# Scoring, placing and sending three of four batch elements inside attention, with expert blocks of 128 rows

**Trace summary.** How to read it: one execution, slowest core, us unless ns; L and a number is a source line. 1 busy time by engine, 2 the same in 40 slices (tenths; PEclk the granted TensorE clock), 3 DMA queues, 4 the chain that set the end, 5 groups by cost and what they waited for, 6 DMA issues and landing times. The chain is left out here.

```text
span 2345.5 us, 35228 instructions
## 1 busy us (share of the span) xinstructions
PE 1718.4 (73%) x11162; PEld 1027.3 (44%) x11162; DVE 1522.2 (65%) x4516; ACT 1185.3 (51%) x2601; POOL 708.7 (30%) x930
## 2 busy tenths in 40 slices
PE   2579999999677766657533345999999994986790
PEld 1223333333367645546422122343434333976680
DVE  5648688887232787777777845788888825244332
ACT  2147587877444544535422121777777762444340
POOL 2013132322261452441333210223232214244533
PEclk9559599999678878878866665899999965998995
DMA  2482112120065422323100003030313001765571
GB/s 77 88 189 36 29 24 42 24 32 1 1 184 162 143 86 74 111 72 118 56 12 9 0 10 48 18 46 20 46 21 45 8 1 56 230 183 167 162 223 38
DMA packets 138705, 169.51 MB, mean 72 GB/s; under 512 B 18034, under 2 KB 110748, under 8 KB 138524
## 3 DMA queue, kind: packets, MB, share of 16 engines
q1 hardware_dynamic: 92248, 131.97, 22.8%
q10 hardware_dynamic: 38084, 18.52, 2.7%
q0 software_dynamic: 8192, 16.79, 2.3%
HBM read 103.75 MB, written 38.81 MB: 61 GB/s over the span
## 5 line engine op out<-in xcount | busy, mean ns | idle before, releaser
L532 ACT ACTIVATE f_pt<-ps 128x512 f32<-128x512 f32 (+3 forms) x1536 | 659.4, 502 | 321.9 <-PE ps L485 314.0
L575 DVE CUSTOM_DVE_ANT_0 f_junk<-ps,sb_mask 128x256 bf16<-128x256 f32 (+3 forms) x1024 | 451.3, 486 | 140.2 <-PE ps L456 136.7
L485 PE MATMUL ps<-f_qt,f_ka 32*128 32x512 f32 (+3 forms) x1536 | 460.5, 471 | 32.9 <-ACT f_pt L532 31.4
L456 PE MATMUL ps<-f_ka,f_qs 32*128 32x512 f32 (+3 forms) x1536 | 358.7, 475 | 70.9 <-DMA f_ka<-f_raw 40.4
L956 PE MATMUL ps<-f_experts_wb,f_experts_h 128*128 128x128 f32 x1920 | 266.5, 298 | 136.2 <-DVE f_experts_yb L1266 136.2
L499 PE MATMUL ps<-f_pt,f_va 128*9 128x512 f32 (+3 forms) x3072 | 359.3, 544 | 0.1
L581 DVE TENSOR_REDUCE f_partial<-ps 128x2 f32<-128x1024 f32 x256 | 309.5, 1219 | 32.8 <-PE ps L456 30.9
L956 PEld LDWEIGHTS ps<-f_experts_wb,f_experts_h 128*128 128x128 f32 x1920 | 253.6, 212 | 150.5 <-issue 145.4
L485 PEld LDWEIGHTS ps<-f_qt,f_ka 32*128 32x128 f32 x1536 | 214.1, 198 | 238.4 <-ACT f_pt L532 200.5
L1063 ACT ACTIVATE f_experts_h<-ps,f_experts_wb 128x256 f32<-128x256 f32 x480 | 194.5, 472 | 214.3 <-PE ps L946 212.8
L456 PEld LDWEIGHTS ps<-f_ka,f_qs 32*128 32x128 f32 x1536 | 155.7, 200 | 312.8 <-DVE f_partial L581 80.2
(11 more groups left out here) (168 smaller groups left out, 2117.9 us busy)
## 6 DMA issues: line engine op xcount, KB each, us to landing
f_experts_wb<-weights SPq DMA_DIRECT2D x120, 578.0 KB, 4.0
f_experts_xb<-rows_in SPq DMA_DIRECT2D x120, 128.0 KB, 4.0
rows_out<-f_experts_yb ACTq DMA_DIRECT2D x120, 128.0 KB, 3.4
f_qs<-f_hi SPq DMA_DIRECT2D x256, 32.0 KB
f_ka<-f_hi SPq DMA_DIRECT2D x256, 32.0 KB
rows_in<-sb_mask SPq DMA_DIRECT2D x4, 1920.0 KB
f_xt<-sb_ft SPq DMA_DIRECT2D x8, 512.0 KB, 2.9
f_qs<-f_raw SPq DMA_DIRECT2D x128, 32.0 KB
```

The costliest lines, as they stand in the source:

```text
L456: last = nc.tensor.matmul(ps[:, c0:c0 + kk1 - kk0], qs[strip(h), g, i * P:(i + 1) * P], ka[strip(h), g, kk0:kk1], start=True, stop=True)
L485: nc.tensor.matmul(bank(bank_at(it, a), width), ka[strip(h), g, j * P:(j + 1) * P], qt[strip(h), n % 2, c0:c0 + width], start=True, stop=T ...
L532: nc.scalar.activation(pt[:, slot(n, it.x), head_of(it, a), 0:width], bank(bank_at(it, a), width), ACT.Exp, scale=SCALE).then_inc(bank_don ...
L575: last = nc.vector.tensor_tensor_reduce(junk[:, it.du % 2, a, 0:width], ps[:, at + a * BANK:at + a * BANK + width], mask[:, BANK - width:B ...
```

**Starting point.**

| | us |
|---|---|
| median of three runs | 2338.1 |
| the profiled execution's own time | 2347.52 |
| its span | 2345.5 |
| TensorE busy (matmuls) | 1718.4 (73%) |
| VectorE busy | 1522.2 (65%) |
| ScalarE busy | 1185.3 (51%) |
| GpSimd busy | 708.7 (30%) |
| attention of the first half-layer ends near | 616 |
| attention of the second half-layer ends near | 1936 |
| mean granted TensorE clock | 0.825 |

**Computes.**

```python
def _L0_ffn_ref(x, ...):                      # 16 heads of 8, E = 8 experts, K = 2, F = 512
    q, k, v = heads of x @ w_qkv
    scores = jnp.where(causal, q @ k.T / jnp.sqrt(hd), lowest)
    o = (softmax(scores) @ v).reshape(b, s, d) @ w_o
    h = layernorm(x + o, g1, b1)
    probs = softmax(h @ wg)
    topv, topi = jax.lax.top_k(probs, K)
    topv = topv / topv.sum(-1, keepdims=True)
    w = (topv[..., None] * one_hot(topi, E)).sum(-2)
    h1 = gelu(einsum('bsd,edf->ebsf', h, w1) + bb1)
    y = einsum('ebsf,efd->ebsd', h1, w2) + bb2
    return layernorm(h + einsum('ebsd,bse->bsd', y, w), g2, b2)

def _L0_attn_ref(q_x, ...):                   # linear attention, fq = elu(q) + 1, fk = elu(k) + 1, then an MLP
    attn = (fq @ (fk.T @ v)) / (fq @ fk.sum + 1e-6)
    x = q_x + attn @ wo + bo
    return x + gelu(ln(x) @ fc_w + fc_b) @ proj_w + proj_b

x = x + 0.5 * _L0_ffn_ref(_layernorm(x), ...)
x = x + _L0_attn_ref(_layernorm(x), ...)
x = x + 0.5 * _L0_ffn_ref(_layernorm(x), ...)
```

**Patch.** The fronts of batch elements 0 to 2 become items of attention's order: transposes of `o` (`FT`), product with `w_o` (`FP`), root (`FS`), norm (`FN`), transposes (`FZ`), logits (`FL`), gain and shift (`FH`), exponential (`FE`), choice (`FC`), ranks and places (`FR`) and the sends (`FD`, two per item) are put at places of `STEP` two to four groups after the element's own last one. They use attention's PSUM units and banks. Element 3 is still done in the experts stage, in step 0, beside the blocks of element 0. Blocks have 128 rows in place of 256, so that a batch element has 16 + 7 = 23 blocks in place of 8 + 7 = 15, with 3 places of one bank for the up product in place of 2 of two, and 2 banks for the down product in place of 1; 7 places for rows, 6 for weights and 4 for results in place of 4, 4 and 3. The rest of the diff moves helper functions and buffers out of the experts stage, with one exponential for both quads of an element, and norms written to `o` in place of a buffer `zf`.

```diff
...
-ROWS = 256
+ROWS = 128
...
-BANKS_OF = {"ST": 2, "P": 1, "V": 1}
-UNIT_KINDS = ("S", "MT", "OT")
+BANKS_OF = {"ST": 2, "P": 1, "V": 1, "FT": 1, "FZ": 1}
+UNIT_KINDS = ("S", "MT", "OT", "FP", "FL", "FR")
+
+
+
+
+FRONT = [
+    (2, 12, "FT", 0), (2, 24, "FT", 1), (2, 38, "FP", 0), (2, 56, "FS", 0),
+    (3, 2, "FN", 0), (3, 12, "FZ", 0), (3, 20, "FZ", 1), (3, 26, "FH", 0), (3, 40, "FH", 1), (3, 34, "FL", 0),
+    (3, 44, "FE", 0), (3, 56, "FC", 0), (4, 0, "FR", 0),
+    *((4, 8 + 7 * t, "FD", t) for t in range(8)),
+]
+PLACED_IN_ATTENTION = B - 1
...
-        for d, kind, x, y in STEP:
+        for place_, (d, kind, x, y) in enumerate(STEP):
+            for after, at, front_kind, i in FRONT:
+                b = (n - after + 1) // NG - 1
+                if at == place_ and (n - after + 1) % NG == 0 and 0 <= b < PLACED_IN_ATTENTION:
+                    order.append((b, front_kind, i, 0))
...
+        X_PLACES, T_PLACES, W_PLACES, Y_PLACES = (7, 3, 6, 4) if ROWS == P else (4, 3, 4, 3)
+        X_AHEAD = X_PLACES - 4 if ROWS == P else 2
+        UP_PLACES, DOWN_BANKS = (3, 2) if ROWS == P else (2, 1)
+        UP_BANKS = FC * ROWS // BANK
...
+        def shift_rows(pool, m):
+            nc.gpsimd.tensor_tensor(four(o, m), four(o, m), wide(rows[:, 0, :]), ALU.mult).then_inc(s["h_gained"], 1)
+            done(pool, "h_gained", m)
+            nc.gpsimd.tensor_tensor(four(o, m), four(o, m), wide(rows[:, 1, :]), ALU.add).then_inc(s["h_ready"], 1)
+
+        def send(pool, g, t):
+
+            T = g * TILES_OF + t
+            if t % 4 == 0:
+                done(pool, "placed", g)
+                done(pool, "h_ready", T // 4)
+            for i in range(2):
+                nc.gpsimd.indirect_dma_start(rows_in[g][:, :], bass.IndirectOffsetOnAxis(ap=place[:, T, i:i + 1], axis=0),
+                                             o[:, T, :], None).then_inc(s[f"sent{g}"], 16)
...
+        def choose(dve, g):
+            done(dve, "ex_ready", g)
+            for t in range(TILES_OF):
+                nc.vector.max(top[:, t, :], ex[:, t, :])
+            dve.drain()
+            nc.vector.memset(top[:, :, 2:8], -1.0)
+            nc.vector.tensor_tensor(total[:, :], top[:, :, 0], top[:, :, 1], ALU.add)
+            dve.drain()
+            for t in range(TILES_OF):
+                nc.vector.match_replace(rest[:, t, :], top[:, t, :], ex[:, t, :], -1.0)
+            nc.vector.reciprocal(total[:, :], total[:, :])
+            dve.drain()
+            nc.vector.tensor_scalar(chosen[:, :, :], rest[:, :, :], 0.0, None, ALU.is_lt).then_inc(s["chosen"], 1)
+            nc.vector.tensor_tensor(share[:, :, :], ex[:, :, :], each(total[:, :]), ALU.mult)
+            dve.drain()
+
+        def rank(at):
+
+            c1 = TILES_OF * E
+            nc.tensor.matmul(ps[:, at:at + c1], earlier[:, :], chosen[:, :, :], start=True, stop=False)
+            for t in range(TILES_OF - 1):
+                nc.tensor.matmul(ps[:, at + (t + 1) * E:at + c1].rearrange("p (t e) -> p t e", e=E), all_ones[:, :],
+                                 chosen[:, t:t + 1, :].to_broadcast([P, TILES_OF - 1 - t, E]),
+                                 start=False, stop=t == TILES_OF - 2)
+            return nc.tensor.matmul(ps[:, at + c1:at + 2 * c1], all_ones[:, :], chosen[:, :, :], start=True, stop=True)
...
+        def place_rows(dve, g, at, emptied):
+            c1 = TILES_OF * E
+            nc.vector.tensor_reduce(count[:, :], ps[:, at + c1:at + 2 * c1].rearrange("p (t e) -> p e t", e=E), AX.X, ALU.add)
+            nc.vector.tensor_tensor(share[:, :, :], share[:, :, :], chosen[:, :, :], ALU.mult)
+            dve.drain()
...
+                        elif it.kind == "FT":
+                            m = 2 * n + it.x
+                            pe.wait_ge(normed, n + 1)
+                            pe.wait_ge(bank_done, it.eu - EXP_BANKS + 1)
+                            turn(bank_at(it), lambda t: o[:, 4 * m + t, :]).then_inc(bank_full, 1)
+                        elif it.kind == "FP":
+                            pe.wait_ge(bank_done, FRONT_BANK[n, "FT", 1] + 1)
+                            for q in range(2):
+                                for t in range(4):
+                                    c0 = unit_at(it) + q * BANK + t * P
+                                    last = nc.tensor.matmul(ps[:, c0:c0 + P], otf[:, q, t * P:(t + 1) * P], w_o_s[:, :],
+                                                            start=True, stop=True)
+                            last.then_inc(unit_full, 1)
+                        elif it.kind == "FZ":
+                            m = 2 * n + it.x
+                            done(pe, "norm4", m)
+                            pe.wait_ge(bank_done, it.eu - EXP_BANKS + 1)
+                            turn(bank_at(it), lambda t: o[:, 4 * m + t, :]).then_inc(bank_full, 1)
+                        elif it.kind == "FL":
+                            pe.wait_ge(bank_done, FRONT_BANK[n, "FZ", 1] + 1)
+                            for t in range(TILES_OF):
+                                c0 = unit_at(it) + t * E
+                                last = nc.tensor.matmul(ps[:, c0:c0 + E], htf[:, t // 4, t % 4 * P:(t % 4 + 1) * P], wg_s[:, :],
+                                                        start=True, stop=True)
+                            last.then_inc(unit_full, 1)
+                        elif it.kind == "FR":
+                            done(pe, "chosen", n)
+                            rank(unit_at(it)).then_inc(unit_full, 1)
...
+                        elif it.kind == "FT":
+                            act.wait_ge(bank_full, it.eu + 1)
+                            if n:
+                                act.wait_ge(unit_full, FRONT_UNIT[n - 1, "FP"] + 1)
+                            nc.scalar.activation(otf[:, it.x, :], bank(bank_at(it)), ACT.Copy).then_inc(bank_done, 1)
+                        elif it.kind == "FS":
+                            for m in (2 * n, 2 * n + 1):
+                                deviations(act, m, 4)
+                        elif it.kind == "FZ":
+                            act.wait_ge(bank_full, it.eu + 1)
+                            if n:
+                                act.wait_ge(unit_full, FRONT_UNIT[n - 1, "FL"] + 1)
+                            gain, shift = fcols[:, E * FC:E * FC + 1], fcols[:, E * FC + 1:E * FC + 2]
+                            nc.scalar.activation(htf[:, it.x, :], bank(bank_at(it)), ACT.Identity, bias=shift,
+                                                 scale=gain).then_inc(bank_done, 1)
+                        elif it.kind == "FE":
+                            emptied(act, FRONT_UNIT[n, "FL"])
+                            nc.scalar.activation(ex[:, :, :], ex[:, :, :], ACT.Exp).then_inc(s["ex_ready"], 1)
...
+                        if it.kind == "FN":
+                            for m in (2 * n, 2 * n + 1):
+                                normalise_rows(dve, m)
+                        if it.kind == "FC":
+                            choose(dve, n)
...
+                        elif it.kind == "FP":
+                            for q in range(2):
+                                m = 2 * n + q
+                                last = nc.vector.tensor_tensor(four(xn, m), four(xn, m), quad((at // BANK) + q), ALU.add)
+                            last.then_inc(unit_done[it.du % 2], 1)
+                            dve.drain()
+                            for m in (2 * n, 2 * n + 1):
+                                moments(dve, lambda t: xn[:, 4 * m + t, :], m, 4)
+                        elif it.kind == "FL":
+                            logits = ps[:, at:at + TILES_OF * E].rearrange("p (t e) -> p t e", e=E)
+                            nc.vector.tensor_reduce(peak[:, :], logits, AX.X, ALU.max)
+                            dve.drain()
+                            nc.vector.tensor_tensor(ex[:, :, :], logits, each(peak[:, :]), ALU.subtract).then_inc(unit_done[it.du % 2], 1)
+                        elif it.kind == "FR":
+                            place_rows(dve, n, at, unit_done[it.du % 2])
...
+                        elif it.kind == "FH":
+                            pool.wait_ge(bank_full, FRONT_BANK[it.n, "FZ", it.x] + 1)
+                            shift_rows(pool, 2 * it.n + it.x)
+                        elif it.kind == "FD":
+                            if (it.n, it.x) == (0, 0):
+                                pool.wait_ge(s_fill, 16 * FILLS)
+                            send(pool, it.n, it.x)
...
-            FRONT_STEP = [-2, -1, 2, 4]
             A, BB, C = QUADS_OF, QUADS_OF + 1, QUADS_OF + 2
             SPAN = 13 if linear else QUADS_OF * LAST
             KA = 0 if linear else 4
-            STEPS = range(FRONT_STEP[0], QUAD + (C if linear else A))
-            X_PLACES, T_PLACES, W_PLACES, Y_PLACES = (7, 3, 6, 3) if ROWS == P else (4, 3, 4, 3)
-            X_AHEAD = X_PLACES - 4 if ROWS == P else 2
```

(132 more changed lines are left out.)

208 lines of the change are left out of this document (50 added, 158 removed).

**Outcome.** The kernel now needs 3.3% more time.

The changed kernel took 2409.6 us (median, 2401.24 to 2422.87), beside 2333.8 us for the kernel before in the same comparison: a ratio of 1.033, 95% interval 1.026 to 1.040. The forecast was 2243 us. The profiled execution has a span of 2404.9 us, against 2345.5 before.

A forecast was written before the change was run, and what follows sets the result against it. TensorE was taken to bound attention, blocks the second half-layer's experts, VectorE and linear attention the first's. Standalone fronts, second and first half-layer gains, then attention's added cost: 2338 - 98 - 44 - 25 + 72 = 2243 us, between 2175 and 2300.

The forecast's parts named there:

- 12 us for a front in attention: Attention stages: each of six fronts taken in was to delay attention by 12 us, 72 us in all.
- 88 us of slack: Second attention stage: VectorE was taken to have 88 us of slack in 430, its in-order queue delaying part of each front.
- priced the front at full clock: Attention stages: each front was to cost 17 us of VectorE and about 7 us of TensorE at full clock.
- 63 us for a group of 23 small blocks: Second experts stage: 57 us from weight loads and rows, 63 with gathers and waits, against 74.5 before; 44 us gained.
- The standalone fronts: Start of each experts stage: removing most of the standalone scoring and placing of two batch elements gains 2 x 49 = 98 us.
- The rest of the gain, forecast as 69 us: Experts stages: 44 us gained in the second half-layer and 25 us in the first.
- The way in which the forecast might fail: Attention held 28 us by each front, small blocks at 3.2 us gaining nothing: 2408 us; slower by over 1%, chance 0.03.
- their full share: Second experts stage: DMA traffic of 226 GB/s at a share of 0.77 was scaled to 294, giving 2.46 us a block.

**Why the prediction was wrong.**

**Main cause.** The change adds six fronts (score, choose, rank, place, send for one batch element) to the attention stages, and the added work on VectorE there costs more than its own length: it holds TensorE up, and TensorE then runs at a lower clock. Attention got 134 and 123 us longer, 257 us in all, which is 43 us a front, while the experts stages and their starts got 187 us shorter (the remaining 11 us lie ahead of the first attention stage, which the change does not touch). That work on VectorE alone does this is shown by the kernel before with nothing added but 58 us of additions on VectorE that nothing reads in each attention stage: it took 2533.5 us in bursts and 2514.6 us spread, beside 2336.3 us, so each added microsecond cost 1.5 to 1.7. How much of the changed kernel's loss it makes is an estimate: the fronts bring VectorE 45.6 us a stage (384.2 against 338.6 us busy), at that price 69 to 77 us of the 123 us in the second attention stage.

**The failed step: 12 us for a front in attention.** The forecast took VectorE to have 88 us of slack in 430 us of attention, so that a front with 17 us of VectorE and 7 us of TensorE would cost 12 us. The work was sized well: 15.2 us of VectorE a front. The slack was not there to be used. TensorE makes scores into one of two PSUM units and VectorE takes their maxima in order; anything else in VectorE's queue delays the emptying of a unit, and TensorE, busy for 95% of the stage, has no later work that it may do instead. In the second attention stage TensorE's time without work rose from 22.7 to 66.2 us, and its waits ended by VectorE from 4.8 to 35.7 us. The idle time of VectorE, busy for 79% of the stage, was mostly waiting for TensorE: 55 of 93 us, in 74 waits, 0.7 us each on average and one of them 9.0 us. It was no room for work in TensorE's path.

**What the forecast left out: the clock.** It priced the front at full clock. In the groups with a front the granted clock was 0.78, 0.61 and 0.81 where it had been 1.00, and the same matmuls of attention took 537, 662 and 544 ns each on average, by kind, in place of 435, 488 and 434. Of 45 us lost in these three groups, 17 are time without work and 28 are longer busy time of TensorE, of which the front's own matmuls make 5 us at most and the slower clock the rest. Over the whole second attention stage the 123 us are 43.5 us without work and 79.5 us of longer busy time, of which the own matmuls make 27 us at most. The rows of the kernel before gave a hint: in the standalone fronts the clock is 0.58 and 0.59, and TensorE is busy for 24 of 56 and 27 of 58 us.

**Was it the other engines of a front?** TensorE's own added work is not it: 144 more transposes in each attention stage, alone and with nothing new to wait for, left the time at 2346.0 us beside 2335.2 us (ratio 1.003, 0.9997 to 1.0067). ScalarE's change of tables for the root, 2 x 1.28 us a front, is a small part at most: without it the changed kernel took 2395.9 us beside 2409.6 us, with overlapping intervals. Masks made by GpSimd, which has the sends in its queue, hold TensorE up four times in the second attention stage, for 8.6 us in all. By the estimate above, 46 to 54 us of the 123 us in that stage are not traced to one part: these small ones, the units and banks that a front holds, and the work of four engines falling together, which no run here separates.

**Block size and DMA.** The forecast gave the second experts stage 63 us for a group of 23 small blocks, bound by weight loads; it took 251 us for four, 62.8 each. The size was right and the reason half wrong. With the fronts moved and blocks of 256 rows the same four groups took 254 us, so the gain there came from the fronts leaving, not from smaller blocks. With the fronts where they were, small blocks alone brought the kernel to 2305.8 us beside 2336.3 us; on top of the moved fronts they bring 12 us by the medians (2409.6 against 2421.5), with overlapping intervals.

**The standalone fronts.** 98 us were forecast for taking two of them out of the path at the start of each experts stage: it was 93 us (54.6 to 9.8, and 57.5 to 9.7). The rest of the gain, forecast as 69 us, was 95 us. So all gains came, 187 us against 167, and one term of the sum, 72 us forecast and 257 us measured, turned the result.

**The way in which the forecast might fail.** It named 2408 us, close to the 2409.6 us measured, by a front holding attention for its whole chain of 28 us and small blocks gaining nothing. The number is met by chance: the hold was 43 us a front, and the gains were there.

**What to carry to other kernels.**

Before moving work into the gaps of a second engine, ask whose data the gaps wait for: where two engines pass units back and forth and one is at 95%, work added to the other can be paid for in full, and again in clock; here it was 1.5 to 1.7 us for each us. Cutting the work into small pieces was no cure here: spread, the additions still cost 178 us in all, beside 197 us in bursts, with overlapping intervals. The engine at 95% could itself take a little more: 144 transposes a stage left the time at a ratio of 1.003 (0.9997 to 1.0067). Price it with stand-in work of the same length before building the real thing, and run the two halves of a change apart: here one half was worth about 30 us, and the other cost more than it hid.

**What the runs showed of the hardware.**

Short waits are enough to lower the clock. With 77 additions spread over VectorE's queue, TensorE was never without work for more than 1.7 us in the second attention stage, yet the granted clock of two groups of heads was 0.71, a mean of stretches at 2.4 and at 1.2 GHz, where the kernel before had 1.00. The other four executions of that kernel had a mean clock of 0.766 to 0.772 over the whole span, against 0.827 to 0.841 for the kernel before beside them. The Trainium skill, page "TensorE: Matmul & The Clock Gate", section "A second HAM failure mode: psum-queue depth-cycling", describes a kernel whose short idles between groups of matmuls make the clock go back and forth. This trace agrees, with 1.7 us as its longest.

A load of ScalarE's function table took 1283 ns in the changed kernel's attention, twice for each front:

```profile
L416 ACT ACT_TABLE_LOAD x1 | 1.3, 1283 | 0.0
L745 ACT ACT_TABLE_LOAD x1 | 1.3, 1283 | 0.0
```

The Trainium skill, page "ScalarE activation tables: per-element evaluation and per-set limits", section "What a function is on this engine", gives the same 1283 ns between two functions of different sets, and the trace agrees.

The DMA engines moved more than the forecast took for their full share: 283 GB/s at a share of 0.84 in the second experts stage, 337 GB/s worked out to full share, where 226 GB/s at 0.77 had been scaled to 294.
